# Perceiver layer: keys of two batches projected in one matmul of 512 columns, values of the even batch between the two halves

**Profile.** One profiled execution on the slowest core, in us unless ns is written; L12 is line 12 of the kernel. 1 busy time (PEld: TensorE's weight loads), 2 busy tenths in 40 slices (PEclk: granted clock), 3 DMA queues, 4 the chain that ended last, 5 costly groups with the idle time before them and its releaser, 6 DMA issues.

```text
span 538.8 us, 12464 instructions
## 1 busy us (share of the span) xinstructions
PE 478.7 (89%) x3656; PEld 328.3 (61%) x3657; DVE 287.8 (53%) x1085; ACT 212.2 (39%) x635; POOL 188.5 (35%) x290
## 2 busy tenths in 40 slices
PE   1979999999999999999999974788879999999991
PEld 1657676676675776776776743535535656566661
DVE  4544544667667658567676677445642333333331
ACT  0136555555454555545545540122512333333330
POOL 4041023354254243334343532243241333333332
PEclk9979999999999999999999995579878999999998
DMA  8401813113205014111100008011121222222221
GB/s 265 147 22 40 274 40 126 52 32 118 69 29 163 22 49 146 37 31 29 49 29 0 10 10 234 12 35 29 35 31 30 39 39 39 39 39 39 39 29 20
DMA packets 33574, 33.91 MB, mean 63 GB/s; under 512 B 7192, under 2 KB 28704, under 8 KB 33552
## 3 DMA queue, kind: packets, MB, share of 16 engines
q1 hardware_dynamic: 28624, 27.59, 17.1%
q0 software_dynamic: 4928, 6.05, 7.0%
HBM read 27.72 MB, written 6.00 MB: 63 GB/s over the span
## 4 chain that ended last, share of the span: by engine, by line
PE 66%; issue 10%; DVE 9%; DMA 6%; POOL 6%; ACT 1%; POOLq 1%; DVEq 0%; ACTq 0%; SPq 0%
PE bank L756 11%; PE bank L651 10%; PE bank L663 8%; PE bank L680 6%; PE bank L744 6%; PE bank L695 4%; DMA work<-expert_x,get_i 3%; PE bank L856 3%; PE bank L772 2%; PE bank L713 2%; PE bank L874 2%; DVE attT_bd L1296 2%; POOL slots L573 1%; PE bank L796 1%; PE bank L846 1%
## 5 line engine op out<-in xcount | busy, mean ns | idle before, releaser
L756 PE MATMUL bank<-arena,work 128*128 x184 | 91.0, 641 | 4.5 <-issue 3.4
L1140 DVE CUSTOM_DVE_ANT_0 work<-bank,mask_add 128x257 f32<-128x257 f32 x128 | 49.6, 424 | 72.3 <-PE bank L680 71.7
L1025 ACT ACTIVATE work<-work,s_min 128x257 f32<-128x257 f32 x128 | 64.2, 504 | 37.1 <-DVE s_min L1140 37.1
L502 POOL DMA_INDIRECT out<-work,add_i x23 | 36.4, 1584 | 91.2 <-DVE work L1229 77.5
L651 PE MATMUL bank<-arena,wk 128*128 128x256 f32 x256 | 65.5, 400 | 0.0
L756 PEld LDWEIGHTS bank<-arena,work 128*128 128x128 f32 x184 | 35.7, 204 | 44.9 <-issue 44.6
L663 PE MATMUL bank<-wv,arena 128*128 128x256 f32 x256 | 61.3, 383 | 0.0
L680 PE MATMUL bank<-arena 32*64 32x257 f32 x512 | 47.5, 404 | 7.2 <-ACT arena L1005 2.9
L651 PEld LDWEIGHTS bank<-arena,wk 128*128 128x128 f32 x256 | 47.1, 194 | 10.8 <-issue 3.6
L663 PEld LDWEIGHTS bank<-wv,arena 128*128 128x128 f32 x256 | 49.4, 193 | 7.0
L744 PE MATMUL bank<-arena,work 128*128 x184 | 43.8, 381 | 3.0 <-DVE work L1245 3.0
(11 more groups left out here) (209 smaller groups left out, 755.4 us busy)
## 6 DMA issues: line engine op xcount, KB each, us to landing
arena<-in_ctxT SPq DMA_DIRECT2D x32, 256.0 KB, 2.8
arena<-in_gate_w SPq DMA_DIRECT2D x8, 512.0 KB, 4.4
arena<-in_up_w SPq DMA_DIRECT2D x8, 512.0 KB, 5.8
arena<-in_down_w SPq DMA_DIRECT2D x8, 512.0 KB, 8.0
x_all<-in_x SPq DMA_DIRECT2D x1, 1024.0 KB, 5.5
expert_x<-xn SPq DMA_DIRECT2D x8, 128.0 KB, 1.7
out<-y SPq DMA_DIRECT2D x8, 128.0 KB, 1.7
expert_x<-zeros SPq DMA_DIRECT2D x3, 128.0 KB, 2.7
```

Of the source, the lines that this page charges most:

```text
L502: g.indirect_dma_start(out=out, out_offset=bass.IndirectOffsetOnAxis(ap=add_i[:, 0:1], axis=0), in_=y_rows, in_offset=None, compute_op=ALU ...
L756: ins = mm(bk[:, :], xgT[:, c, :], arena[:, bass.ds(w + (k * DC + c) * F, F)], start=(c == 0), stop=(c == DC - 1))
L1025: a.activation(p_exp[i][:, g, :], s_m[g][:, :], ACT.Exp, bias=s_min[:, g:g + 1], scale=-1.0, accum_out=p_sum[i][:, g:g + 1]).then_inc(exp_ ...
L1140: w.tensor_tensor_reduce(out=s_m[g][:, :], in0=bank[2 + g % 2][:, 0:K], in1=mask_add[:, :], scale=1.0, scalar=BIG, op0=ALU.add, op1=ALU.mi ...
```

**Starting point.**

| what | value |
|---|---|
| time, median of 3 | 540.79 us |
| the profiled execution: its time, its span | 540.7 us, 538.8 us |
| mean granted TensorE clock | 0.945 |
| TensorE busy | 478.7 us, 89% |
| VectorE, ScalarE, GpSimd busy | 287.8, 212.2, 188.5 us |
| chain that ended last: TensorE, "issue", VectorE | 66%, 10%, 9% |
| key matmuls L651, 256 of 256 columns | busy 65.5 us, from 25.1 to 309.8 us |
| value matmuls L663, 256 of 256 columns | busy 61.3 us |
| key copies L1005, 64 of 128x256 | busy 26.9 us, 469 ns median |

**Reference program.**

```python
x = x + xattn(layernorm(x), ctx, ctx, mask, ...)   # ctx: 32 batches x 257 rows x 256
x = x + diff_attn(layernorm(x), ...)
x = x + moe(layernorm(x), ...)

def xattn(q, k, v, mask, wq, bq, wk, bk, wv, bv, wo, bo):
    q_s = split_heads(q @ wq.T + bq)               # 16 heads of 16
    k_s = split_heads(k @ wk.T + bk)
    v_s = split_heads(v @ wv.T + bv)
    score = einsum('bhqd,bhkd->bhqk', q_s, k_s) / 4
    score = where(mask == 0, -10000.0, score)
    out = einsum('bhqk,bhkd->bhqd', softmax(score), v_s)
    return merge_heads(out) @ wo.T + bo
```

**Change tried.** For an even j, `project` first computes the first 128 output dimensions of the keys of batches j and j + 1 in matmuls of 512 columns into all of bank 0, then the values of batch j, then the second 128 dimensions into the same bank. For an odd j it computes only values. ScalarE copies each half with one activation of 128x512 (`keys_out`), the first ahead of the values' copy and the second behind it. The context buffers of the four batches and the two key buffers become slices of one tensor each. Reloads of an even context buffer wait for the second key half.

```diff
@@ -142,8 +142,9 @@
             sizes = {n: k for n, k in zip(names, shape)}
             return part.rearrange(f"p ({' '.join(names)}) -> p {' '.join(names)}", **sizes)
 
-        ctx_b = [cut([DC, KM]) for _ in range(BT)]
-        kT = [cut([DC, K]) for _ in range(2)]
+        ctx_all = cut([BT, DC, KM])
+        ctx_b = [ctx_all[:, j, :, :] for j in range(BT)]
+        kT = cut([2 * DC, K]).rearrange("p (i c) k -> p i c k", i=2)
         v = [cut([KT, D]) for _ in range(2)]
         q_bd = [cut([DC, 2, S]) for _ in range(BT)]
         taken[0] = E * EW - 2 * T * D
@@ -376,7 +377,10 @@
                 fixed = isinstance(s, int)
                 for j in range(BT):
                     if not fixed or s < T:
-                        sp.wait_ge(v_ps, (s - 1) * BT + j + 1)
+                        if j % 2 == 0:
+                            sp.wait_ge(k_ps, (s - 1) * BT + j + 2)
+                        else:
+                            sp.wait_ge(v_ps, (s - 1) * BT + j + 1)
                         load_context(s, j)
                     if j == 1 and (not fixed or s >= 3):
                         sp.wait_ge(xn2_ready, s - 2)
@@ -641,16 +645,23 @@
             def first(t, n=0):
                 return isinstance(t, int) and t <= n
 
+            def project_keys(t, j, oc):
+
+                b = t * BT + j
+                if oc == 0:
+                    for i in range(2):
+                        pe.wait_ge(ctx_in[j + i], 16 * (t + 1))
+                if oc or not first(b):
+                    pe.wait_ge(k_evac, b + oc)
+                for c in range(DC):
+                    ins = mm(bank[0][:, :], wk[:, c, oc * P:(oc + 1) * P], ctx_all[:, j:j + 2, c, :],
+                             start=(c == 0), stop=(c == DC - 1))
+                ins.then_inc(k_ps, 1)
+
             def project(t, j):
                 b = t * BT + j
-                pe.wait_ge(ctx_in[j], 16 * (t + 1))
-                if not first(b):
-                    pe.wait_ge(k_evac, b)
-                for oc in range(DC):
-                    for c in range(DC):
-                        ins = mm(bank[0][:, oc * KM:(oc + 1) * KM], wk[:, c, oc * P:(oc + 1) * P], ctx_b[j][:, c, :],
-                                 start=(c == 0), stop=(c == DC - 1))
-                ins.then_inc(k_ps, 1)
+                if j % 2 == 0:
+                    project_keys(t, j, 0)
                 if not first(b):
                     pe.wait_ge(v_evac, b)
                 if not first(t, 2) or (t == 2 and j > 0):
@@ -663,14 +674,17 @@
                         ins = mm(bank[1][:, kt * D:(kt + 1) * D], ctx_b[j][:, c, kt * P:(kt + 1) * P], wv[:, c, :],
                                  start=(c == 0), stop=(c == DC - 1))
                 ins.then_inc(v_ps, 1)
+                if j % 2 == 0:
+                    project_keys(t, j, 1)
 
             def scores(t, j, c):
                 b = t * BT + j
                 i = j % 2
                 if first(b):
                     pe.wait_ge(bias_ready, 1)
+                if j % 2 == 0:
+                    pe.wait_ge(k_evac, b + c + 1)
                 if c == 0:
-                    pe.wait_ge(k_evac, b + 1)
                     pe.wait_ge(batch_ready, b + 1)
                 for g in (2 * c, 2 * c + 1):
                     if not (isinstance(b, int) and b == 0 and g < 2):
@@ -679,7 +693,7 @@
                         at_q, at_s = 64 * (g % 2) + 32 * half, 64 * half
                         ins = mm(bank[2 + g % 2][at_s:at_s + 64, 0:K],
                                  q_bd[j][at_q:at_q + 32, c, :, :].rearrange("p h q -> p (h q)"),
-                                 kT[i][at_q:at_q + 32, c, :], start=True, stop=True)
+                                 kT[at_q:at_q + 32, i, c, :], start=True, stop=True)
                     ins.then_inc(s_ps, 1)
 
             def turn(t, j, c):
@@ -989,6 +1003,12 @@
                 block_gate(n, follow)
                 block_silu(n)
 
+            def keys_out(b, oc):
+
+                act.wait_ge(k_ps, b + oc + 1)
+                a.activation(kT[:, :, oc, 0:KM], bank[0][:, :].rearrange("p (i k) -> p i k", i=2), ACT.Identity,
+                             bias=cols[:, 1, oc:oc + 1]).then_inc(k_evac, 1)
+
             def body(t, cross, attend, close):
                 misc = bank[7]
                 before_last, last = (isinstance(t, int) and t == n for n in (T, T + 1))
@@ -999,18 +1019,17 @@
                     i = j % 2
                     has_prev = cross if j else (not (isinstance(t, int) and t <= 0) and (cross or attend))
                     if cross:
-                        a.copy(kT[i][:, :, KM:K], k_tail[:, :, bass.ds(b, 1)])
-                        act.wait_ge(k_ps, b + 1)
-                        for oc in range(DC):
-                            ins = a.activation(kT[i][:, oc, 0:KM], bank[0][:, oc * KM:(oc + 1) * KM], ACT.Identity,
-                                               bias=cols[:, 1, oc:oc + 1])
-                        ins.then_inc(k_evac, 1)
+                        if j % 2 == 0:
+                            a.copy(kT[:, :, :, KM:K], k_tail[:, :, bass.ds(b, 2)].rearrange("p c i -> p i c").unsqueeze(3))
+                            keys_out(b, 0)
                     if j == 3 and close:
                         act.wait_ge(lg_centred, t - 1)
                         a.activation(lg_e[:, :], lg_c[:, :], ACT.Exp, accum_out=lg_sum[:, :]).then_inc(lg_exp, 1)
                     if cross:
                         act.wait_ge(v_ps, b + 1)
                         a.copy(v[i][:, :, :], bank[1][:, :].rearrange("p (k d) -> p k d", k=KT)).then_inc(v_evac, 1)
+                        if j % 2 == 0:
+                            keys_out(b, 1)
                     if has_prev:
                         act.wait_ge(pT_ps, 2 * b - 1)
                         a.copy(pT[0][:, :, :], bank[4][:, :].rearrange("p (k n) -> p k n", k=KT)).then_inc(pT0_evac, 1)
```

**Estimate beforehand.** The prediction took TensorE to bound the tile loop; 12.5 us of new waits less 5 us of vanishing waits less 3.7 us of matmul saving made it about 4 us slower, 544.5 us, range 537 to 549.5 us.

**Outcome.** Slower: a run takes 1.1% more time than it did.

The changed kernel takes 547.25 us (median of six runs, 544.38 to 548.45) against 540.34 us (538.63 to 542.43): a ratio of 1.0114, 95% interval 1.0089 to 1.014. It is slower by about 6.9 us. The profiled execution after took 544.38 us, the fastest of its six, with a span of 542.5 us, so the two traces differ by only 3.7 us.

What follows compares the result with a forecast made beforehand.

Steps and rivals of the forecast that it cites:

- its sum: Whole kernel: 12.5 us of new waits, less 5 us of vanishing waits, less 3.7 us of matmul saving, about 4 us slower.
- the rank matmuls wait about 0.8 us: Step j = 3: the routing chain doesn't move, so about 0.8 us of the removed key work comes back as a wait.
- The slack itself: Step j = 3 before the change: 1.06 us from the end of gates to the start of the rank matmuls.
- the self-attention scores ahead of it wait some 0.3 us: Step j = 3, ahead of the rank matmuls: an estimated 0.3 us more wait for the self-attention scores.
- the second key half waits about 1.05 us for the exponential: Step j = 0: second key half needs bank 0 copied, behind ScalarE's exponential; a wait of about 1.05 us.
- the 0.58 us at the scores: Step j = 0: the scores' present wait of 0.58 us vanishes, part of some 5 us given back over six tiles.
- the wait for the transposed weights: Later in step j = 0: a wait similar to 0.58 us, for the self-attention weights, vanishes; part of the 5 us.
- a pair of batches saves 0.23 us of matmul work: Key matmuls: eight of 512 columns take 3.43 us against 3.66 us a pair, saving 3.7 us over 16 pairs.
- the foreseen waits: New TensorE waits in steps j = 3 and j = 0, about 12.5 us over six tiles.

Runs made afterwards that it cites:

- all three edits: Changed kernel with self-attention weighing written to bank 0, exponential behind the first key half's copy, rank matmuls behind step 3's second transposes: 532.91 us, ratio 0.9859.

**Why the prediction was right, and where its sum was not.**

Slower, 544.5 us (537 to 549.5), was forecast; 547.25 us came, against 540.34 us before. The direction and the mechanism were right; that the number came so near is partly luck, as the sum below shows. The main cause is the one named: the keys of odd batches move into the even steps, the odd steps lose work that covered latencies of other engines, and TensorE waits there. Three waits of 0.75, 0.78 and 0.77 us a tile, 13.0 us in the trace, came for two of 0.58 and 0.53 us, 5.5 us, that went. With other work put in front of all three, the changed kernel took 532.91 us.

- That routing doesn't move and the rank matmuls wait about 0.8 us: right. In both traces step 2 happens to end at 157.06 us, `gates` end at 161.83 us behind it, and the wait is 0.75 us. The slack itself was misread by a little: the forecast took the 1.06 us from the end of `gates` to the rank matmuls, but these start 0.26 us behind `gates` even when they wait for them, so 0.80 us could be lost free of charge.
- That the self-attention scores ahead of it wait some 0.3 us: about right. They start 2.03 us after the values of their step (157.06 to 159.09 us), 1.82 us before. Half of these 0.2 us is the start that now falls on the values; the other half fits a wait for GpSimd's masked queries, which end at 158.95 us in both traces, 0.14 us ahead of the scores after the change.
- That the second key half waits about 1.05 us for the exponential: right, and closely. The copy was forecast to let it start 4.5 us after the first half, and it started after 4.48 us (165.12 to 169.60 us). The record shows 0.78 us of idle time; by the distance between starts, 2.67 us where the values alone take 1.73 us, the wait is 0.94 us. With the exponential moved behind the key copy alone, the kernel took 543.22 us in place of 547.25 us.
- That the 0.58 us at the scores and the wait for the transposed weights vanish, some 5 us: right, 5.5 us.
- That a pair of batches saves 0.23 us of matmul work, 3.7 us in all: wrong, and the mis-sized term. It set eight wide instructions without a start, 3.43 us, against two narrow groups with a start of 0.1 us each, 3.66 us. In the first tile, which has no routing or self attention, a pair takes 13.84 us before (43.51 to 57.35) and 13.82 us after (38.87 to 52.69). With the key matmuls cut back to 256 columns at the new place, a tile takes 39.53 us against 39.51 us. The 1.83 us of a batch's keys is eight times 0.215 us of streaming and 0.1 us of start behind a group of small matmuls. The streaming is the same at twice the width, and the start falls on the first projection of each step, whichever it is. After the change the values take 1.73 us in even steps, where keys run ahead of them, and 1.83 us in odd steps, where they come first. The Trainium skill, page "TensorE: Matmul & The Clock Gate", section "Back-to-back issue gap", gives N / 2.4 + 2.5 ns at the full clock as the gap of an isolated matmul of N columns, and warns that in a stream the formula counts too much at 512 columns. As an estimate from that formula, half as many matmuls of twice the width would save only 2.5 ns for each one less. The trace agrees that the time grows with the columns, 0.429 us for 512 and 0.215 us for 256; each is about twice N / 2.4 ns for these float32 records, and no lower time for the wide ones in a stream shows here.
- Not in the sum at all: the values of batch 1 wait 0.77 us, six times, 4.6 us. The prediction asked what the removed keys covered in steps 3 and 0, not in step 1. There the values go to bank 1 right after TensorE wrote the weighed self attention to it, and ScalarE must have read that; the keys in between, 1.83 us, hid it. With the weighed self attention in bank 0 alone, the kernel took 543.5 us.
- Not in the sum either: the second key half fills a wait of the first scores for GpSimd, 2.22 us down to 0.51 us, 1.7 us gained once.

Put right by the idle times of the records, the sum is 13.0 us of new waits, less 5.5 us, less 1.7 us, with no matmul saving: 5.8 us, and about 1.2 us for the later start of the self-attention scores. The measured difference is 6.9 us. The missed wait and the saving that didn't exist, 8.3 us together, were by luck partly offset: the foreseen waits were priced at 12.5 us and came to some 9.6 us (4.5 + 3.9 + 6 x 0.2), and 1.7 us were gained at the start.

That the terms add up to nearly 6.9 us proves little, since idle times leave part of a wait out: a values group is recorded with 1.89 us, and the next group can start after 1.73 us. The steady tile is a better test. By distances between starts it loses 0.82, 0.94 and 0.83 us at the three waits (1.41 less 0.59, 2.67 less 1.73 and 1.41 less 0.58) and regains 0.65 and 0.39 us at the two that went (1.18 less 0.53 and 1.18 less 0.79); the self-attention scores cost 0.1 us, and one more group pays a start of 0.1 us. That is 1.75 us; 1.74 us were measured (39.51 against 37.77 us).

The tile loop of the two traces differs by 9.65 us between the self-attention scores of tiles 1 and 7, and the spans by only 3.7 us. The rest is 4.3 us gained before that and 1.6 us behind it. About 3.1 us of the first is the low clock at 30 to 40 us in the execution before (9.13 us from 31.02 to 40.15 us, for groups that take 6.06 us at the full clock), not the change; without it the spans would differ by some 6.8 us. How often that low clock occurs stays open, as each kernel has one trace. The part behind the loop took 224.5 to 227.0 us over the traces of all six kernels, so its 1.6 us isn't shown to come from the change.

**What to carry to other kernels.**

In an engine's fixed program order, work is also cover: before moving a block, list for each place it leaves every wait behind it with its slack, buffers that are to be free as well as data that is to be ready. Joining the keys of two batches into fewer, wider matmuls saved no time here; before counting on such a saving, compare the distance between groups at both widths and see on which group the start falls afterwards. Where a move uncovers a wait, look for a free bank or for work that can go ahead of it: here that turned 6.9 us of loss into 7.3 us under the kernel before. What the same moves would give without the joined keys was not run.

**What the runs showed of the hardware that was not expected.**

- Twice the columns took twice the time: 0.429 us for a float32 instruction of 512 columns, 0.215 us for one of 256. The extra 0.1 us at the head of a group of keys or values appears behind small matmuls or a wait and is gone behind a full projection: the same second key half took 1.83 us behind its wait and 1.71 us without it.
- TensorE's granted clock over 30 to 40 us, after the first scores had waited, was 0.66 in the execution of the kernel before, where these waits were 2.22 and 0.71 us; with 0.51 and 0.71 us in the changed kernel it was 1.00. It was also 1.00 with cut matmuls and with bank 0, and 0.83 with the exponential moved and with all three edits. The groups at the low level of the kernel before took about twice as long (3.58 against 1.83 us), which is 1.2 against 2.4 GHz. Apart from the cut matmuls, the traces with 0.83 and 1.00 run the same TensorE instructions up to there, so it differs between executions too.
